# Reordering a recurrence's preparation and moving weighted one-hot columns from VectorE to GpSimd in a two-layer kernel

## The chip, the cores and the metric

The kernel runs on one core of one Trainium2 chip, as one launch. The metric is device time in microseconds (us), the median of three runs. A core has a matrix engine (TensorE, PE in the rows; PEld is its weight load), VectorE (DVE), ScalarE (ACT), GpSimd (POOL) and SyncE (SP, which issues the DMAs). Each engine works through its own list of instructions in order; an instruction that waits for a semaphore holds everything behind it on its engine.

## What is computed

Two layers over x of shape 2 x 1024 x 128, each of the form x + mixer(norm(x)) + memory(norm(x)).

```
# layer 0: a state-space recurrence in both directions, plus a product-key memory
xc, z = split(rmsnorm(x) @ inproj.T);  xc = silu(causal_conv(xc))
xdbl  = xc @ xproj.T;  dt = softplus(xdbl[:R] @ dtw.T + dtb);  B, C = rest of xdbl
h = exp(dt*A)*h + (dt*xc)*B;   y = h . C      (per time step)
out = (y + xc*D) * silu(z) @ outproj.T
# memory: top 8 of 64 x 64 key sums, per token and head; softmax weights over the 8
o = gelu(x . key_in[idx]) * softmax(scores);   sum of o * key_out[idx]
# layer 1: a gated linear recurrence, plus 4 usable experts with the top 2 chosen
xh = sqrt(1-s^2) * (x @ W_x + b);  gx, ga = sigmoid(xh @ W_g + b);  a = ga * s
h = a*h + sqrt(1-a^2) * gx*xh      (per time step);   (dx + h @ W_o + b_o) / 2
y = sum over experts  w_e * (silu(x @ w1) * (x @ w3)) @ w2
```

## The kernel before

The program runs four parts in order. A part is a block: all engines meet at its end.

**Prepare** (`mamba_prepare`, 0 to about 157 us). There are four units u = 0 to 3 (two sequences, two directions); a unit has two halves h of 128 channels, each tile 128 x 1024. TensorE works through the list `jobs`: `xc` and `z` (input projections), `xd` (the 96-row projection), `dt`, `bt` (transposes of B) and `uT` (transposes of dt*xc). Job i uses PSUM region i % 4 and waits until job i-4 has been read. In the list, `xd` of unit u-1 stands ahead of `xc` of unit u, and `dt` of unit u-1 behind it. ScalarE, for unit v = u-1: copies `xd` (line 221), takes Abs and Relu of `dt` (230, 231), Exp (234), copies `uT` of an older unit (238), takes Ln (244), and then SiLU of unit u's `xc` and `z` (248, 251). VectorE runs the convolution of unit u (318, 321: four taps per half, reading PSUM) and then the softplus steps of unit u-1 (333, 337, 342, 346). GpSimd makes `u_t` = dt*xc (189), and the convolution of unit u waits for `u_t` of unit u-2, whose buffers it takes over. SyncE stores xc, C and dt to HBM.

**Core** (`mamba_core`, 157 to about 487 us): the 128 scans. The change does not touch it.

**Memory and second layer** (`memory_and_second_layer`). A start-up (487 to about 600 us) finishes layer 0 and prepares the first chunk; then four chunks j of 512 tokens follow. In a chunk: TensorE's `scatter(j)` multiplies, token by token, the one-hot rows `rone` with the weighted one-hot columns `cw` (256 pairs of tokens, 16 banks k of 16); VectorE adds the two halves of each bank (`total`, line 1099), GpSimd multiplies them with the GELU values (`products`, 848); `mixed` contracts with key_out; VectorE normalizes; then `xh`, the gates and the experts' hidden tiles follow. There are 22 hidden tiles per chunk in two halves of 11 (`hidden`: TensorE line 1471, ScalarE SiLU 909 and copy 910, GpSimd multiplies 840); ScalarE may start tile i only when GpSimd has finished tile i-2. After each 11 tiles, `outputs` follow on TensorE.

VectorE meanwhile prepares the next chunk n = j+1: `select`, `indices`, `columns` (1158, the unweighted columns `cone`), `rows` (1158, 16 instructions), `weighted` (1178 and 1186); and for n2 = j+2 the top-8 searches `find` (1031, 1038) and `all_cells` (1044 to 1055). The columns are multiplied by two halves of a weight: VectorE does tokens 0 to 127 in four instructions (1186), GpSimd tokens 128 to 255 in four (859), after its hidden tiles. The layer-1 recurrence is split: `gated` (1223) ahead of `rows`, and `recur` (1227 to 1238) after `weighted`; its buffers `xh`, `gx`, `ga`, `root` lie in `ev` and `sm`, which the scatter uses too. ScalarE makes its Square and Sqrt (943, 945) after the first 11 hidden tiles. The tail of VectorE's chunk is `gate`, `add_up` 0 and 1, `find` 0 to 2, `add_up` 2, `find` 3, `all_cells`, `add_up` 3, `finish`, and then `total` of the next chunk.

Of the kernel before, what the change touches and what calls it, by code (L numbers as in the profile page):

```python
# [11 lines left out]
ALU = mybir.AluOpType  # L12
# [3 lines left out]
P = 128  # L16
# [28 lines left out]
def mamba_prepare(nc, io, t, m):  # L45
# [4 lines left out]
    with ExitStack() as ctx:  # L50
# [3 lines left out]
        def sem(name):  # L54
# [35 lines left out]
        abs_ok, e_ok, s_ok, ln_ok, dt_ok, u_ok, ulast_ok = (  # L90
            sem(n) for n in ("abs_ok", "e_ok", "s_ok", "ln_ok", "dt_ok", "u_ok", "ulast_ok"))
# [10 lines left out]
        for u in range(UNITS + 2):  # L102
# [33 lines left out]
        with nc.Block() as block:  # L136
            @block.sync
            def _(sp):
# [6 lines left out]
                for u in range(UNITS + 1):  # L145
                    if u >= 1:
                        sp.wait_ge(xd_ok, u)
                        sp.dma_start(io["scr_c"][u - 1], xd[R + NS:XD, (u - 1) % 2, :]).then_inc(cs_ok[u - 1], 16)
                    if u < UNITS:
                        sp.wait_ge(xc_ok, 2 * u + 2)  # L150
                        for h in range(HV):
                            sp.dma_start(io["scr_xc"][u, h], xc[:, u % 2, h, :]).then_inc(xcs_ok[u], 16)
                    if u >= 1:
# [39 lines left out]
            def _(act):  # L193
# [17 lines left out]
                for u in range(UNITS + 2):  # L211
                    v = u - 1
                    back = 1 <= u <= UNITS
                    if back:
                        d = v % DIRS
                        i0 = 2 * v
                        act.wait_ge(mm_ok, at["xd", v, 0] + 1)
                        if v >= 2:
                            act.wait_ge(mm_ok, at["bt", v - 2, 0] + 1)
                            act.wait_ge(cs_ok[v - 2], 16)  # L220
                        nc.scalar.activation(xd[:, v % 2, :], reg[at["xd", v, 0] % 4][0:XD, :], ACT.Copy).then_inc(xd_ok, 1)
                        for h in range(HV):
                            ps = reg[at["dt", v, h] % 4]
                            act.wait_ge(mm_ok, at["dt", v, h] + 1)
                            if v >= 1:
                                act.wait_ge(dt_ok, i0)
                            if v >= 2:
                                wait_u(act, v - 2, 1)
                                act.wait_ge(dts_ok[v - 2], 16 * HV)
                            nc.scalar.activation(e_t[:, h], ps[:], ACT.Abs, bias=dtb[:, d, h:h + 1]).then_inc(abs_ok, 1)  # L230
                            nc.scalar.activation(dt_t[:, v % 2, h], ps[:], ACT.Relu, bias=dtb[:, d, h:h + 1]).then_inc(pre_ok, 1)
                        for h in range(HV):
                            act.wait_ge(abs_ok, i0 + h + 1)
                            nc.scalar.activation(e_t[:, h], e_t[:, h], ACT.Exp, scale=-1.0).then_inc(e_ok, 1)
                    if u >= 2:
                        for h in range(HV):
                            act.wait_ge(mm_ok, at["uT", u - 2, h] + 1)
                            nc.scalar.activation(m["uT"][:, u - 2, :, h * P:(h + 1) * P],
                                                 reg[at["uT", u - 2, h] % 4][:].rearrange("t (n e) -> t n e", e=P),
                                                 ACT.Copy).then_inc(uT_ok, 1)  # L240
                    if back:
                        for h in range(HV):
                            act.wait_ge(rest_ok, i0 + h + 1)
                            nc.scalar.activation(s_t[:, h], s_t[:, h], ACT.Ln).then_inc(ln_ok, 1)
                    if u < UNITS:
                        for h in range(HV):
                            act.wait_ge(conv_ok, 2 * u + h + 1)
                            nc.scalar.activation(xc[:, u % 2, h, :], xc[:, u % 2, h, :], ACT.Silu).then_inc(xc_ok, 1)
                        for h in range(HV):
                            act.wait_ge(mm_ok, at["z", u, h] + 1)  # L250
                            nc.scalar.activation(m["zs"][:, u, h, :], reg[at["z", u, h] % 4][:], ACT.Silu).then_inc(z_ok, 1)
                    if back:
                        act.wait_ge(mm_ok, at["bt", v, 0] + 1)
                        bt = reg[at["bt", v, 0] % 4][:, 0:LB * 2 * NS].rearrange("t (n r) -> t n r", r=2 * NS)
# [1459 lines left out]
```

## Time and profile before

| what | value |
|---|---|
| median of three runs | 1060.81 us (1058.37 to 1060.85) |
| the profiled execution's own time | 1060.22 us |
| its span, first to last instruction | 1058.4 us |
| busy: TensorE, VectorE, ScalarE, GpSimd | 80%, 78%, 59%, 51% of the span |
| mean granted TensorE clock | 0.911 of 2.4 GHz |

The busy shares are averages over parts that have different limits, so no engine is the bound of the whole. What an edit is worth has to be read from the part in which it lies: from what ends each wait there.

### The profile page before, as it was taken

Reading aid. Unit: us, or ns where it says so; the run is one execution under the profiler, and the core shown is the slowest. Engines: PE = TensorE matmul, PEld = TensorE weight load, DVE = VectorE, ACT = ScalarE, POOL = GpSimd, SP = SyncE. Lnnn points to the kernel's source line nnn. Section 1 sums busy time; section 2 is a strip of 40 time slices with the busy share of each in tenths; the row PEclk is TensorE's granted clock in tenths of the full one; section 3 lists DMA queues with packets and bytes.
Section 4 is the critical chain, followed back from the end, with each engine's and each line's share of the span. In section 5 each row is a group of like instructions: output and inputs, shape, how many; then the busy total and the mean of one; then the engine's idle time right before and its main releaser. Section 6 shows DMA issues by size and latency. Waiting matters only on the chain.

```text
span 1058.4 us, 14051 instructions
## 1 busy us (share of the span) xinstructions
PE 851.2 (80%) x4736; PEld 499.3 (47%) x4736; DVE 825.2 (78%) x2202; ACT 628.3 (59%) x1120; POOL 534.6 (51%) x314
## 2 busy tenths in 40 slices
PE   2677737988988888897353389997999799987998
PEld 2223324444444444444251364666465665575566
DVE  5466647999999999995999979996898879931021
ACT  4367769999999999981432146423554246422452
POOL 0022206999998998992001326554176508471432
PEclk9888867999999999997777699998899999997799
DMA  2125214325326234205110000000000000000000
GB/s 76 42 80 161 82 43 125 94 61 135 84 71 194 77 76 104 61 20 198 59 41 11 2 1 1 1 2 23 1 1 0 24 1 1 0 23 1 0 1 11
DMA packets 22529, 52.60 MB, mean 50 GB/s; under 512 B 3918, under 2 KB 10993, under 8 KB 22073
## 3 DMA queue, kind: packets, MB, share of 16 engines
q1 hardware_dynamic: 22457, 51.71, 16.9%
q8 instruction: 37, 0.61, 0.2%
q14 instruction: 35, 0.29, 0.1%
HBM read 40.95 MB, written 10.75 MB: 49 GB/s over the span
## 4 chain that ended last, share of the span: by engine, by line
PE 27%; DVE 21%; POOL 2%; ACT 2%; issue 1%; DVEq 0%; ACTq 0%
PE hps L1471 5%; DVE wide L1158 4%; PE sps L1471 4%; DVE i L1038 4%; PE yps L1462 3%; PE sim L1490 2%; PE yps L1490 2%; DVE s L1031 2%; POOL hid L840 2%; PE sps L1453 1%; DVE sm L1099 1%; PE sps L1429 1%; DVE sc L1074 1%; ACT ev L888 1%; PE yps L1488 1%
## 5 line engine op out<-in xcount | busy, mean ns | idle before, releaser
L631 POOL TENSOR_TENSOR hc<-hst,cb 128x1024 f32<-128x1024 f32 x128 | 300.1, 2374 | 50.7 <-DVE hst L593 49.5
L593 DVE TENSOR_TENSOR_SCAN hst<-dA,dbx 128x1024 f32<-128x1024 f32 x128 | 286.1, 2272 | 7.9 <-ACT dA L575 5.2
L840 POOL TENSOR_TENSOR hid<-hid,h 128x512 f32<-128x512 f32 x88 | 140.1, 1603 | 197.9 <-ACT h L910 197.3
L564 ACT ACTIVATE prod<-wide,BT 128x256 f32<-128x256 f32 x442 | 188.9, 497 | 3.1 <-PE dbx L513 2.7
L513 PEld LDWEIGHTS dbx<-ident,prod 128*128 128x128 f32 x1024 | 112.6, 143 | 147.8 <-DVE hst L593 91.2
L513 PE MATMUL dbx<-ident,prod 128*128 128x128 f32 x1024 | 142.3, 283 | 41.2 <-DVE hst L593 26.9
L575 ACT ACTIVATE dA<-dtr,Au 128x1024 f32<-128x1024 f32 x128 | 145.6, 1139 | 1.1 <-DVE hst L593 1.0
L537 PE MATMUL yps<-hc,red 128*64 128x512 f32 x512 | 139.2, 624 | 3.5 <-POOL hc L631 3.5
L1158 DVE TENSOR_TENSOR wide<-ecell,iota_r 128x2048 f16<-128x2048 f16 x64 | 104.1, 1698 | 0.0
L1471 PE MATMUL hps<-x2T,w 128*128 128x512 f32 x176 | 87.0, 618 | 1.0 <-ACT h L910 0.9
L1471 PE MATMUL sps<-x2T,w 128*128 128x512 f32 x176 | 84.2, 601 | 0.7 <-ACT h L910 0.7
L859 POOL TENSOR_TENSOR cw<-cw,wp 128x1024 f16<-128x1024 f16 x16 | 30.7, 1948 | 90.0 <-DVE cw L1186 90.0
L189 POOL TENSOR_TENSOR u_t<-dt_t,xc 128x1024 f32<-128x1024 f32 x6 | 16.7, 2803 | 112.2 <-DVE dt_t L346 112.2
L888 ACT ACTIVATE ev<-sps 128x256 f32<-128x256 f32 x64 | 24.6, 384 | 81.5 <-PE sps L1453 79.8
L848 POOL TENSOR_TENSOR gg<-sm,gg 128x256 f32<-128x256 f32 x64 | 45.5, 728 | 50.7 <-DVE sm L1099 50.7
L1453 PE MATMUL sps<-cw,wide 128*128 128x32 f16 x1024 | 41.4, 200 | 28.0 <-DVE sm L1099 27.8
L909 ACT ACTIVATE hid<-sps 128x512 f32<-128x512 f32 x44 | 26.3, 597 | 62.0 <-PE sps L1471 53.0
L1471 PEld LDWEIGHTS hps<-x2T,w 128*128 128x128 f32 x176 | 33.6, 196 | 44.7 <-issue 31.3
L1471 PEld LDWEIGHTS sps<-x2T,w 128*128 128x128 f32 x176 | 33.4, 194 | 44.0 <-issue 30.7
L909 ACT ACTIVATE hid<-hps 128x512 f32<-128x512 f32 x44 | 26.3, 599 | 46.4 <-PE hps L1471 36.3
L1453 PEld LDWEIGHTS sps<-cw,wide 128*128 128x128 f16 x1024 | 36.2, 102 | 34.3 <-DVE sm L1099 31.9
L1490 PE MATMUL yps<-w,hid 128*128 128x128 f32 x320 | 44.2, 285 | 0.0
(246 smaller groups left out, 1418.0 us busy)
## 6 DMA issues: line engine op xcount, KB each, us to landing
cb<-scr_c SPq DMA_DIRECT2D x64, 256.0 KB, 4.0
dtr<-scr_dt SPq DMA_DIRECT2D x32, 256.0 KB, 5.7
scr_xc<-xc SPq DMA_DIRECT2D x8, 512.0 KB, 3.6
scr_dt<-dt_t SPq DMA_DIRECT2D x8, 512.0 KB, 4.6
xch<-scr_xc SPq DMA_DIRECT2D x8, 512.0 KB, 4.7
w<-w_dram SPq DMA_DIRECT2D x1, 2816.0 KB
w<-w_dram SPq DMA_DIRECT2D x1, 1408.0 KB
wide<-wq_dram SPq DMA_DIRECT2D x1, 1024.0 KB, 6.3
```

What stands on the lines that cost most here:

```text
L513: last = nc.tensor.transpose(dbx[k % 2][:, n * P:(n + 1) * P], prod[:, g % NP, n, q].rearrange("t i e -> t (i e)"), t["ident"][:])
L537: last = nc.tensor.matmul(yps[q // 2][E64 * j:E64 * j + E64, cols], m["red"][:], hc[:, (k + j) % NHC, cols], start=False, stop=(p == NPAIR ...
L564: ins = nc.scalar.activation(out, u_, ACT.Copy, scale=b_)
L575: nc.scalar.activation(dA[:, k % NA], m["dtr"][:, q], ACT.Exp, scale=m["Au"][:, u, QE * p + q:QE * p + q + 1]).then_inc(dA_ok, 1)
L593: nc.vector.tensor_tensor_scan(hst[:, k % NH], dA[:, k % NA], dbx[k % 2][:], 0.0, ALU.mult, ALU.add).then_inc(scan_ok, 1)
L631: nc.gpsimd.tensor_tensor(hc[:, k % NHC], hst[:, k % NH], cb[:, g % NC_], ALU.mult).then_inc(hc_ok, 1)
L840: nc.gpsimd.tensor_tensor(h, h, h3[:, i % 2], ALU.mult).then_inc(hid_ok, 1)
L909: nc.scalar.activation(hid[:, i % TILES], hbank[i % 2][0], ACT.Silu)
L1158: return nc.vector.tensor_tensor(out, idx[:, t0:t1, None, :].to_broadcast([P, t1 - t0, half, 2]), iota_r[:, 0:cols].rearrange("p (c x) -> ...
L1453: last = nc.tensor.matmul(sps[k % 2][:, :, :, :, s].rearrange("r w b c -> r (w b c)"), rone[:, tok], cw[:, tok].rearrange("p w c -> p (w c ...
L1471: ins = nc.tensor.matmul(hbank[i % 2][w], w13[:, w, p, k * P:(k + 1) * P], x2T[:], start=True, stop=True)
L1490: last = nc.tensor.matmul(ybank[q][:, g], hid[:, k, blk], w2[:, p, k], start=False, stop=(k == tile0 + FULL - 1))
```

## The change

In prepare, the job list gets another order: both `xc` jobs of unit u come first (with the older `uT` between them from u = 3 on), and `xd`, `dt`, `z` and `bt` of unit u-1 follow as one run. `xc` jobs have PSUM regions 0 and 1 to themselves; all others alternate between 2 and 3. ScalarE's order becomes: SiLU of `xc` of unit u, Ln of unit u-1, `uT` of unit u-2, then `xd`, Abs, Relu, Exp, `z` and `bt` of unit u itself. The difference of the softplus goes to `s_t` instead of `e_t`.

In the second layer, the recurrence's buffers move into hidden tiles 7 to 10; VectorE does the whole `recur` (with `gated`'s multiply) ahead of `rows`; ScalarE does Square and Sqrt ahead of the hidden tiles, and waits for the recurrence's result before hidden tile 7. VectorE's four column multiplies go; GpSimd does all eight, and announces each portion of 64 tokens; TensorE's scatter waits for the four portions one after the other.

```diff
-            jobs += [("xd", u - 1, 0)] * back
-            jobs += [("xc", u, 0), ("xc", u, 1)] * front
-            jobs += [("dt", u - 1, 0), ("dt", u - 1, 1)] * back
-            if u >= 2:
-                jobs += [("uT", u - 2, 0), ("uT", u - 2, 1)]
-            jobs += [("z", u, 0), ("z", u, 1)] * front
-            jobs += [("bt", u - 1, 0)] * back
+            jobs += [("xc", u, 0)] * front
+            if u >= 3:
+                jobs += [("uT", u - 3, 0), ("uT", u - 3, 1)]
+            jobs += [("xc", u, 1)] * front
+            jobs += [("xd", u - 1, 0), ("dt", u - 1, 0), ("dt", u - 1, 1)] * back
+            jobs += [("z", u - 1, 0), ("z", u - 1, 1), ("bt", u - 1, 0)] * back
...
+        for job in jobs:
+            if job[0] == "xc":
+                bank[job] = job[2]
+            else:
+                bank[job] = 2 + turn % 2
+                turn += 1
+            older[job] = held.get(bank[job])
+            held[bank[job]] = job
...
-        xh = root = ev[:].rearrange("r a b c s -> r (a b c s)")
-        gx, ga = (sm[:, 2 * k:2 * k + 2].rearrange("r a b c s -> r (a b c s)") for k in range(2))
+        xh, gx, ga, root = (hid[:, LRU_TILE + k] for k in range(4))
...
@@ GpSimd: weighted @@
-                    for t0 in range(P, PAIRS * P, WPIECE):
+                    for t0 in range(0, PAIRS * P, WPIECE):
...
-                    last.then_inc(late_ok, 1)
+                        last.then_inc(late_ok, 1)
...
@@ ScalarE: hidden and chunk @@
+                        if i == LRU_TILE:
+                            act.wait_ge(h_ok, j + 1)
...
+                    nc.scalar.activation(root, ga, ACT.Square, scale=a_col[:, 0:1]).then_inc(sq_ok, 1)
+                    act.wait_ge(sq_ok, j + 1)
+                    nc.scalar.activation(root, root, ACT.Sqrt, scale=-1.0, bias=1.0).then_inc(root_ok, 1)
                     hidden(j, 0, EARLY)
...
@@ VectorE: weighted and chunk @@
-                    for t0 in range(0, P, WPIECE):
-                            last = nc.vector.tensor_tensor(out, one, w, ALU.mult)
...
-                    gated(j)
+                    recur(j, link, after)
                     if n is not None:
                         rows(0, PAIRS * P)
-                        weighted(n, made)
-                    recur(j, link, after)
+                        weighted(n)
                     gate(j, link, after)
...
@@ TensorE: scatter @@
-                        if k == BANKS:
-                            pe.wait_ge(late_ok, j + 1)
+                        if k % (WPIECE // SLOTS) == 0:
+                            pe.wait_ge(late_ok, PAIRS * P // WPIECE * j + k * SLOTS // WPIECE + 1)
```

## Rows read from the trace of the kernel before

**Rows 1.** Busy time by stretch: start:end length, engines' busy us (instructions), clock, DMA.
```profile
0.00:157.40 157.40, 92.97 (x256) 44.81 (x256) 92.78 (x143) 89.65 (x117) 17.92 (x15) 0.83 0.25 81
```

**Rows 2.** Timeline of prepare, softplus of unit 1 to that of 2: start us, us.
```profile
96.81 2.35 DVE L346 TENSOR_TENSOR dt_t<-dt_t,e_t 128x1024 f32<-128x1024 f32 x2
98.11 5.57 POOL L189 TENSOR_TENSOR u_t<-dt_t,xc 128x1024 f32<-128x1024 f32 x2 [23.36 <-DVE dt_t L346]
...
104.22 1.02 ACT L221 ACTIVATE xd<-prep_ps 96x1024 f32<-96x1024 f32 x1 [3.53 <-PE prep_ps L401]
...
106.04 1.34 DVE L318 TENSOR_SCALAR xc<-prep_ps,convw,convb 128x1024 f32<-128x1024 f32 x1 [6.87 <-PE prep_ps L398]
107.42 3.92 DVE L321 SCALAR_TENSOR_TENSOR xc<-prep_ps,convw,xc 128x1023 f32<-128x1023 f32 x3
...
109.56 1.11 ACT L230 ACTIVATE e_t<-prep_ps,dtb 128x1024 f32<-128x1024 f32 x1 [4.33 <-PE prep_ps L404]
...
124.15 2.35 DVE L346 TENSOR_TENSOR dt_t<-dt_t,e_t 128x1024 f32<-128x1024 f32 x2
```

**Rows 3.** Groups of prepare by form, ScalarE: busy us, mean ns of one.
```profile
L231 ACT ACTIVATE dt_t<-prep_ps,dtb 128x1024 f32<-128x1024 f32 x8 | 8.9, 1115 | 0.0
...
L234 ACT ACT_TABLE_LOAD x4 | 5.1, 1283 | 0.1
```

**Rows 4.** Timeline of prepare, TensorE alone, unit 2.
```profile
98.84 5.34 PE L401 MATMUL prep_ps<-xc,xpw 128*96 128x512 f32 x8 [2.75 <-ACT xc L248]
...
107.55 3.70 PE L404 MATMUL prep_ps<-xd,dtw 64*128 64x512 f32 x8
```

**Rows 5.** Timeline of prepare's last steps, VectorE and ScalarE.
```profile
150.99 2.35 DVE L351 TENSOR_TENSOR u_t<-dt_t,xc 128x1024 f32<-128x1024 f32 x2
...
156.04 1.02 ACT L238 ACTIVATE wide<-prep_ps 128x1024 f32<-128x1024 f32 x1 [0.68 <-PE prep_ps L384]
```

**Rows 6.** Timeline of the start-up's end, VectorE, GpSimd and TensorE.
```profile
575.01 2.50 DVE L1186 TENSOR_TENSOR cw<-cw,wp 128x1024 f16<-128x1024 f16 x4
...
577.60 7.94 POOL L859 TENSOR_TENSOR cw<-cw,wp 128x1024 f16<-128x1024 f16 x4 [90.04 <-DVE cw L1186]
...
600.89 4.65 PE L1453 MATMUL sps<-cw,wide 128*128 128x32 f16 x80 [12.65 <-DVE sm L1099]
```

**Rows 7.** Timeline of chunk 0, GpSimd, VectorE and TensorE.
```profile
645.92 21.15 POOL L840 TENSOR_TENSOR hid<-hid,h 128x512 f32<-128x512 f32 x10 [0.40 <-ACT h L910]
...
648.20 27.89 DVE L1158 TENSOR_TENSOR wide<-ecell,iota_r 128x2048 f16<-128x2048 f16 x16
...
689.54 1.13 DVE L1275 TENSOR_TENSOR xw<-pick 128x16 f32<-128x16 f32 x1
...
694.84 1.88 PE L1422 MATMUL hps<-weff,xb 128*128 128x512 f32 x4
...
697.43 7.58 POOL L859 TENSOR_TENSOR cw<-cw,wp 128x1024 f16<-128x1024 f16 x4
...
697.51 0.13 DVE L1022 COPY mark<-off 128x1 f32<-128x1 f32 x1
...
712.71 0.43 DVE L1055 TENSOR_TENSOR cand<-s,s 128x256 f32<-128x256 f32 x1
```

**Rows 8.** Timeline of chunk 1's tail, VectorE and GpSimd.
```profile
814.89 0.15 DVE L1022 COPY mark<-off 128x1 f32<-128x1 f32 x1 [2.90 <-PE hps L1422]
...
816.42 7.58 POOL L859 TENSOR_TENSOR cw<-cw,wp 128x1024 f16<-128x1024 f16 x4
...
830.11 0.42 DVE L1055 TENSOR_TENSOR cand<-s,s 128x256 f32<-128x256 f32 x1
```

**Rows 9.** Timeline from chunk 2 to chunk 3, GpSimd and TensorE.
```profile
929.38 7.58 POOL L859 TENSOR_TENSOR cw<-cw,wp 128x1024 f16<-128x1024 f16 x4
...
943.14 1.42 POOL L848 TENSOR_TENSOR gg<-sm,gg 128x256 f32<-128x256 f32 x2 [6.18 <-DVE sm L1099]
...
955.62 9.04 PE L1462 MATMUL yps<-ko,gg 128*128 128x128 f32 x64 [1.95 <-POOL gg L848]
```

More of the change, by code:

```diff
@@ L211, in _ @@
                 for u in range(UNITS + 2):
[L212 to L244, printed above, removed]
                     if u < UNITS:
@@ new lines, in _ @@
+                    if u >= 2:
+                        for h in range(HV):
+                            job = ("uT", u - 2, h)
+                            act.wait_ge(mm_ok, at[job] + 1)
+                            nc.scalar.activation(m["uT"][:, u - 2, :, h * P:(h + 1) * P],
+                                                 reg[bank[job]][:].rearrange("t (n e) -> t n e", e=P), ACT.Copy).then_inc(uT_ok, 1)
+                    if u < UNITS:
+                        d = u % DIRS
+                        job = ("xd", u, 0)
+                        act.wait_ge(mm_ok, at[job] + 1)
+                        if u >= 2:
+                            act.wait_ge(mm_ok, at["bt", u - 2, 0] + 1)
+                            act.wait_ge(cs_ok[u - 2], 16)
+                        nc.scalar.activation(xd[:, u % 2, :], reg[bank[job]][0:XD, :], ACT.Copy).then_inc(xd_ok, 1)
+                        for h in range(HV):
+                            job = ("dt", u, h)
+                            act.wait_ge(mm_ok, at[job] + 1)
+                            if u >= 1:
+                                act.wait_ge(sub_ok, 2 * (u - 1) + h + 1)
+                            if u >= 2:
+                                wait_u(act, u - 2, 1)
+                                act.wait_ge(dts_ok[u - 2], 16 * HV)
+                            nc.scalar.activation(e_t[:, h], reg[bank[job]][:], ACT.Abs, bias=dtb[:, d, h:h + 1]).then_inc(abs_ok, 1)
+                            nc.scalar.activation(dt_t[:, u % 2, h], reg[bank[job]][:], ACT.Relu, bias=dtb[:, d, h:h + 1]).then_inc(pre_ok, 1)
+                        for h in range(HV):
+                            act.wait_ge(abs_ok, 2 * u + h + 1)
+                            nc.scalar.activation(e_t[:, h], e_t[:, h], ACT.Exp, scale=-1.0).then_inc(e_ok, 1)
+                        for h in range(HV):
+                            job = ("z", u, h)
+                            act.wait_ge(mm_ok, at[job] + 1)
+                            nc.scalar.activation(m["zs"][:, u, h, :], reg[bank[job]][:], ACT.Silu).then_inc(z_ok, 1)
+                        job = ("bt", u, 0)
+                        act.wait_ge(mm_ok, at[job] + 1)
+                        bt = reg[bank[job]][:, 0:LB * 2 * NS].rearrange("t (n r) -> t n r", r=2 * NS)
+                        nc.scalar.activation(m["BT"][:, u], bt[:, :, 0:NS], ACT.Copy).then_inc(bt_ok, 1)
@@ L371, in _ @@
                 pe.wait_ge(inw_ok, DIRS)
-                for i, job in enumerate(jobs):
+                for job in jobs:
                     kind, u, h = job
                     b, d = u // DIRS, u % DIRS
-                    if i >= 4:
-                        wait_drained(pe, jobs[i - 4])
+                    out = reg[bank[job]]
+                    if older[job]:
+                        wait_drained(pe, older[job])
                     if kind == "xd":
@@ L383, in _ @@
                         for n in range(LB):
-                            last = nc.tensor.transpose(reg[i % 4][:, n * P:(n + 1) * P], u_t[:, u % 2, h, n * P:(n + 1) * P], t["ident"][:])
+                            last = nc.tensor.transpose(out[:, n * P:(n + 1) * P], u_t[:, u % 2, h, n * P:(n + 1) * P], t["ident"][:])
                         last.then_inc(mm_ok, 1)
@@ L660 @@
 EARLY = 3
+LRU_TILE = TILES - 4
 RPIECE = 16
@@ L1172, in rows, with weighted @@
                         one_hot(rone, RR, rb, t0, t0 + RPIECE)
-                def weighted(n, made):
-                    link, after = links(n, step_ok, PER, made)
+                def weighted(n):
                     dve.wait_ge(hi_ok, 2 * n + 2)
-                    link(nc.vector.tensor_tensor(wp[:, 1], wr[:, :, None].to_broadcast([P, PAIRS * P, 2]), wp[:, 0], ALU.subtract))
-                    after()
-                    for t0 in range(0, P, WPIECE):
-                        span = slice(t0, t0 + WPIECE)
-                        for part in range(WPARTS):
-                            out, half = halves(cw[:, span, part], 2 * CC)
-                            one, _ = halves(cone[:, span], 2 * CC)
-                            w = wp[:, part, span, None, :].to_broadcast([P, WPIECE, half, 2])
-                            last = nc.vector.tensor_tensor(out, one, w, ALU.mult)
-                    last.then_inc(hot_ok, 1)
+                    nc.vector.tensor_tensor(wp[:, 1], wr[:, :, None].to_broadcast([P, PAIRS * P, 2]), wp[:, 0], ALU.subtract).then_inc(hot_ok, 1)
                 def normed(j, link, after):
```

48 lines of the change are left out of this document (20 added, 28 removed).

## The prediction

> **What bounds the kernel now.** I read the table by stretch first, then the chain that ended last, and then the timeline of each place that the edits touch, engine by engine. In prepare no engine is busy for more than 60% of 157 us [rows 1], so its length is made of waits. One period, from one unit's softplus to the next, takes 27.3 us (96.81 to 124.15), and the reader can see the waits hand over: VectorE ends at 99.2, GpSimd's `u_t` at 103.7, yet the next convolution starts only at 106.04, because its `xc` product stands behind `xd` on TensorE; and ScalarE, after `xd`, waits 4.33 us for `dt`, because `xc` stands ahead of that one [rows 2]. In the start-up VectorE is the chain: TensorE waits 12.65 us for its first sum [rows 6]. In the chunks TensorE is the chain for most of the time. At the tail of chunk 0 VectorE is behind: it starts its second search at 697.51, 1.6 us after the product for it (first of the pair at 694.84) can have ended [rows 7]. At the tail of chunk 1 VectorE waits 2.90 us for that product [rows 8]. From there on, searches and candidate cells on VectorE set when the next chunk's sums begin. Chunk 2 has no searches, and there GpSimd's products end last ahead of `mixed` [rows 9].
>
> **Prepare.** The same instructions in another order, so only waits can change. I work out a schedule from these durations: a convolution half is 1.34 + 3.92 = 5.2 us, 10.4 a unit; the two subtracts or adds 2.35 a pair, the first two softplus steps 3.7 together; a pass of ScalarE over one half 1.0 to 1.1, a table load 1.28; `u_t` 2.8 a half [rows 2, 3]; `xd` 5.34 as it mostly ran, one `dt` half 3.70 / 2 = 1.9 [rows 4].
>
> VectorE's period in the new order is 10.4 + 3.7 + 4.7 = 18.8 us, plus the wait for `u_t`, whose second half ends 4.5 us after the last add (99.16 to 103.68) [rows 2]: 23.3. That wait was hidden behind TensorE's lateness and is what is late next. ScalarE's period: SiLU of `xc` 2.0, Ln 1.3 + 2.0, `uT` 2.0, `xd` 1.0, Abs and Relu 4.2, Exp 1.3 + 2.0, `z` 1.3 + 2.0, `bt` 0.3, in all 19.4; plus the wait for `xd`, which cannot start before the first `uT` copy has freed its PSUM region (5.3 less the second copy, 4.4), plus 2.0 for the first `dt`: 25.8. If TensorE is at its higher clock, `xd` takes some 3.5 (eight products, as the two halves of `dt` are in 3.70), and the period is 23.9 [rows 4].
>
> Unit 0 gains nothing: `z` and the next SiLU now stand ahead of Ln in ScalarE's queue, so its `dt` comes about 3 us later, at 73.3, and `u_t` at 77.7; the next convolution starts then, about when it did. From there: convolution ends at 88.2, adds of unit 1 end at 96.6 (99.2 before), `u_t` at 101.1, the convolution starts there (106.04 before) and ends at 111.5. ScalarE is free of `bt` only at 112.7, so adds of unit 2 end at 121.8 (126.5 before). The last unit has no convolution, and ScalarE's queue alone sets it: `uT` copy 119.0, `xd` product to 124.4, its copy and `dt` to 127.5, Abs and Relu to 131.7, Exp to 135.0, `z` and `bt` to 138.5, Ln to 141.8, adds to 145.6. Before, the last `u_t` started at 150.99 and the last `uT` copy ended at 157.06, 6.1 later [rows 5]; now at 151.6. The gain is 5.4 us. If unit 2's `xd` is slow too it is 3.5; if unit 3's is fast, 7.3. The stores move past `xd` in SyncE's queue; each is wanted a whole unit later, so nothing for them.
>
> **Start-up.** VectorE's four column multiplies go, 2.4 us straight off its queue, and everything behind it (searches of chunk 1, first sums) comes earlier by that. GpSimd's eight take 2 x 7.94 = 15.9 us from about 575 on [rows 6] and end near 591; the first scatter needs no more than portion 0 (there by 579) before the first sum, near 598, since two banks are all that it may run ahead. Gain 2.4; nothing on the other side.
>
> **GpSimd for VectorE.** Four such multiplies cost VectorE 2.50 us and GpSimd 7.94 or, with less traffic, 7.58 [rows 6, 7]: 3.1 times as much. The Trainium skill (GPSIMD Engine Reference, section "Engine selection") advises against GpSimd for elementwise work, as about 2 times slower with two inputs; this case's ratio is worse, and with 2 a chunk's eight would take 10 us instead of 15.2, none of the collisions below would happen, and the gain would be 3.4 us larger. I go by the rows.
>
> **Chunk 0.** The recurrence goes ahead of `rows`. While `rows` runs, both engines slow each other: ten GpSimd tiles take 21.15 us and 16 rows 27.89 [rows 7]. Moving the recurrence up shifts this overlap to later tiles, when GpSimd falls behind less; against it stand ScalarE's Square, Sqrt and a table load ahead of the first tile, 2.6 us (two passes over half a tile, and 1.28), which I count as lying mostly in its wait for TensorE's first tile. Net for TensorE's first 11 tiles: 0.6 earlier. VectorE has 2.6 us less to do and is on time for its second search, which then starts with the end of TensorE's product, at 694.24 + 1.88 / 2 + 0.1 = 695.3, instead of at 697.51. The first candidate cell follows 15.2 us later (697.51 to 712.71), at 710.5. But GpSimd now works on columns until 696.8 + 2 x 7.58 = 712.0.
>
> Does that hold VectorE? The searches read PSUM and were not slowed by such multiplies (697.51 to 712.71 with them, 814.89 to 830.11 with them as well) [rows 7, 8]. The cells read two tensors in SBUF, and no row shows them beside a column multiply. The nearest row is `xw`, also of that kind: 16 elements a partition in 1.13 us, beside GpSimd's tiles [rows 7]. So the bounds are no delay and a wait until GpSimd's last multiply ends; I take the second. By the Trainium skill (SBUF — State Buffer, section "SBUF: two separate sides") the port pair that the two engines share is locked for a whole instruction, also against VectorE instructions with two SBUF inputs, and the loser waits; by it chunk 0 would start its cells at 712.0, without it at 710.5. The row of `xw` agrees. Gain in chunk 0: 712.71 - 712.0 = 0.7, with bounds 2.2 and -0.3.
>
> **Chunk 1.** TensorE is the chain, so what VectorE saves does not count; the first 11 tiles gain 0.3. Cells would start at 829.8, but GpSimd multiplies until 816.1 + 15.2 = 831.3, where they started at 830.11 [rows 8]: 1.2 lost, with bounds 0.3 gained and 1.4 lost.
>
> **Chunk 2.** Tiles gain 0.6. GpSimd's columns end at 928.8 + 15.2 = 944.0, and its products began at 943.14 [rows 9], now wanted at 942.5. Starting 1.5 late, it gains 0.14 per pair (1.42 against a pace of 12.48 / 8 = 1.56), 1.1 over eight, so `mixed` starts 0.4 later than it could: 0.2 gained, between 0.6 and -0.9. The waits for portions cost nothing here: portion 3 is there at 944, and its bank comes at about 951. **Chunk 3** makes no columns or rows; Square and Sqrt fit into ScalarE's wait for TensorE, and the chain stays TensorE's: 0.
>
> **Sum**, against the profiled execution's 1060.22 us (0.06% below the median of 1060.81): 5.4 + 2.4 + 0.7 - 1.2 + 0.2 = 7.5 less, 1052.7 us.
>
> **The rivals.**
> - *No collision.* If the cells and products do not wait for GpSimd, chunks 0 to 2 give 2.2 + 0.3 + 0.6 = 3.1, and the time is 1060.2 - 5.4 - 2.4 - 3.1 = 1049.3. For it: searches run beside the multiplies untouched. Against it: `xw` [rows 7]. Chance 0.2.
> - *Prepare gives nothing.* ScalarE's period of 25.8 is only 1.5 under the old 27.3. If each of three periods has 1.5 us more of hand-overs than I count, and `xd` stays slow, only the start-up's 2.4 less a net 0.3 in the chunks is left: 1058.1. Chance 0.22.
> - *Slower: the recurrence holds the hidden tiles.* ScalarE's tile 7 now waits for the recurrence. Its six instructions start at about 646.5, ahead of where `rows` started (648.20), and GpSimd reaches tile 7 at about 645.9 + 6 x 2.1 = 658.6 [rows 7], so ScalarE must start it by 657. I expect the recurrence at about 654. If each of the six waits for a tile of GpSimd and a stalled tile holds both, at 2.1 x 2, it ends at 671.7: TensorE loses 14 us, in three chunks up to 42. It decides the sign from an end after 657 + (7.5 + 3.2) / 3 = 660.6 on; with 6 us lost in each chunk the time is 1052.7 + 18 = 1071. Against it: the same small instructions took 1.1 us each beside tiles [rows 7], so six take some 7. Chance 0.06.
>
> **How the numbers follow.** The forecast has 0.52. About 0.3% (3.2 us) is what a measurement of this kernel can tell from no change. The forecast's own bounds add to 1048.0 to 1057.0, and TensorE's clock, half in some stretches, may fall differently after every shift (2 us either way). The range reaches from the first rival to just past the second: 1047 to 1059. Faster by over 0.3% means under 1057.6: nearly all of the forecast (0.48), all of the first rival, a third of the second (0.08): 0.76. Within: the rest of the second and a little of the others, 0.17. Slower: 0.07.
>
> **What the profile after would show.** Prepare ending near 152, with each convolution starting right after `u_t`, and ScalarE without a gap of 4.3 between `xd` and Abs; first sums of chunk 0 earlier by 7.8 in all; eight column multiplies of 1.9; cells stretched in the tails of chunks 0 and 1; `h_ok` ahead of tile 7. The prediction is wrong if ScalarE's period in prepare stays above 26, if VectorE stands in the cells for more than 2 us, or if ScalarE waits for the recurrence.

## The result and the profile after

The changed kernel takes 1053.68 us (median of 3 runs, 1052.96 to 1054.3) against 1060.81: a ratio of 0.994, with a 95% interval of 0.9916 to 0.9964. Measured again in ten runs beside 22 of the kernel before it was 1053.94 against 1058.57, 0.9958 (0.9942 to 0.9975). The two agree: it is faster, by 0.4 to 0.6%, and by the second interval at least by 0.25%. Runs of one kernel spread by some 5 us (1055.81 to 1061.08 for the kernel before in the second set), so terms of one or two us are read from the traces and not from medians. The profiled execution took 1053.68 us, its span 1051.8 against 1058.4, so 6.6 us are to be found in the trace.

Where they come from is read by following the same instruction in both traces: the last `uT` copy, `wp` of the start-up, the first sums of each chunk, the product `mixed` of chunk 3, the end.

| stretch | before, us | after, us | change | forecast |
|---|---|---|---|---|
| prepare, to the end of the last `uT` copy | 157.06 | 152.23 | -4.8 | -5.4 |
| from there to the start-up's `wp` | 417.24 | 418.88 | +1.6 | 0 |
| `wp` to the first sums of chunk 0 | 26.11 | 23.61 | -2.5 | -2.4 |
| chunk 0, first sums to first sums | 115.95 | 115.99 | 0.0 | -0.7 |
| chunk 1 | 117.40 | 116.02 | -1.4 | +1.2 |
| chunk 2 | 108.88 | 109.28 | +0.4 | -0.2 |
| chunk 3, to the end | 115.76 | 115.79 | 0.0 | 0.0 |
| sum | 1058.40 | 1051.80 | -6.6 | -7.5 |

The total came out near the forecast; three of its terms did not, and one stretch that had no term moved too.

**Prepare.** Timeline of the changed kernel's prepare (start us, us, engine, line, tiles, count, and in brackets the idle time before with what ended it), against [rows 2, 4, 5]:

```profile
95.71 5.56 POOL L196 TENSOR_TENSOR u_t<-dt_t,xc 128x1024 f32<-128x1024 f32 x2 [17.74 <-DVE dt_t L354]
...
100.96 1.11 ACT L249 ACTIVATE e_t<-prep_ps,dtb 128x1024 f32<-128x1024 f32 x1 [2.13 <-PE prep_ps L412]
101.37 1.34 DVE L324 TENSOR_SCALAR xc<-prep_ps,convw,convb 128x1024 f32<-128x1024 f32 x1 [4.60 <-issue]
...
118.34 6.40 PE L409 MATMUL prep_ps<-xc,xpw 128*96 128x512 f32 x8 [2.88 <-ACT wide L231]
...
151.21 1.02 ACT L231 ACTIVATE wide<-prep_ps 128x1024 f32<-128x1024 f32 x1 [0.68 <-PE prep_ps L393]
```

The convolution of unit 3 starts at 101.37, 0.1 us after the last of GpSimd's `u_t` (95.71 + 5.56), not at 106.04 behind TensorE; ScalarE's wait ahead of Abs is 2.13 instead of 4.33. Unit 3's `xd` took 6.40 us, at a granted clock of 0.57, most of it at TensorE's lower level.

**Start-up.** Timeline of the changed kernel, against [rows 6]:

```profile
571.88 15.49 POOL L866 TENSOR_TENSOR cw<-cw,wp 128x1024 f16<-128x1024 f16 x8 [89.11 <-DVE wp L1186]
...
595.20 3.68 PE L1447 MATMUL sps<-cw,wide 128*128 128x32 f16 x64 [12.50 <-DVE sm L1108]
```

GpSimd's eight multiplies end at 587.4, VectorE goes straight on, and TensorE's wait for the first sum ends 5.7 us earlier than before. Between prepare and here 1.6 us were lost. They lie in one group of 32 small products; timeline of TensorE, first the kernel before, then the changed one:

```profile
487.20 5.44 PE L1569 MATMUL yps<-wide 128*128 128x32 f32 x32 [1.81 <-PEq L451]
```

```profile
482.41 7.00 PE L1563 MATMUL yps<-wide 128*128 128x32 f32 x32 [1.82 <-PEq L459]
```

The same 32 instructions are 1.56 us longer. The table by stretch gives the reason (the clock is the last column but two): it was granted 0.66 before, 0.50 now, that is the lower of TensorE's two levels (1.2 of 2.4 GHz) all the way.

```profile
487.20:492.70 5.50, 5.44 (x32) 5.30 (x32) 3.74 (x16) 3.49 (x5) 0.36 (x3) 0.66 0.73 203
```

```profile
482.40:489.50 7.10, 7.00 (x32) 6.88 (x32) 3.73 (x16) 3.53 (x5) 0.37 (x3) 0.50 0.79 234
```

**Chunk 0.** Timeline of the changed kernel from the early recurrence to the first cell, VectorE, ScalarE, TensorE and GpSimd, against [rows 7]:

```profile
638.01 0.60 ACT L918 ACTIVATE hid<-hps 128x512 f32<-128x512 f32 x1
639.15 1.98 PE L1465 MATMUL hps<-x2T,w 128*128 128x512 f32 x4 [0.32 <-ACT h L919]
639.56 1.23 DVE L1221 TENSOR_TENSOR carry<-hT,follows 128x1 f32<-128x1 f32 x1
...
645.65 1.22 DVE L1233 TENSOR_TENSOR_SCAN hT<-hid 128x512 f32<-128x512 f32 x1
650.26 0.60 ACT L918 ACTIVATE hid<-sps 128x512 f32<-128x512 f32 x1 [1.13 <-POOL hid L847]
...
690.02 0.15 DVE L1031 COPY mark<-off 128x1 f32<-128x1 f32 x1 [5.18 <-PE hps L1416]
691.54 15.13 POOL L866 TENSOR_TENSOR cw<-cw,wp 128x1024 f16<-128x1024 f16 x8
704.72 2.09 DVE L1053 TENSOR_SCALAR i<-i 128x256 f32<-128x256 uint32 x1
706.74 0.28 DVE L1054 CAST i<-i 128x256 f32<-128x256 uint32 x1
707.05 0.43 DVE L1064 TENSOR_TENSOR cand<-s,s 128x256 f32<-128x256 f32 x1
```

The recurrence ends at 646.87, and ScalarE's tile 7 at 650.26 waits for GpSimd, not for it. VectorE now has 5.18 us to spare ahead of its second search and starts it 95.30 us after the chunk's first sum (690.02 - 594.72) instead of 97.10 (697.51 - 600.41): 1.80 gained. At 704.72 the first instruction behind the searches, which turns the found positions into numbers (L1053), takes 2.09 us where it took 0.29 in the kernel before:

```profile
712.18 0.29 DVE L1044 TENSOR_SCALAR i<-i 128x256 f32<-128x256 uint32 x1
```

It ends when GpSimd's eighth multiply ends (691.54 + 15.13 = 706.67): 1.80 lost again. The cells behind it run at their usual 0.43.

**Chunk 1** is 1.4 us shorter. TensorE's hidden tiles, kernel before and changed kernel:

```profile
757.80 3.62 PE L1471 MATMUL hps<-x2T,w 128*128 128x512 f32 x4
761.22 2.27 PE L1471 MATMUL sps<-x2T,w 128*128 128x512 f32 x4
```

```profile
751.25 1.88 PE L1465 MATMUL hps<-x2T,w 128*128 128x512 f32 x4
...
820.74 2.10 DVE L1053 TENSOR_SCALAR i<-i 128x256 f32<-128x256 uint32 x1
```

In the kernel before TensorE's clock had fallen towards its lower level over the first tiles here (0.63 granted from 756 to 764), with no wait of the engine since 743.7; now it has not (1.00 from 750 to 758). The hold of VectorE is there in this chunk too, 2.10 us. Its second search now starts 95.33 us after the chunk's first sum instead of 98.53, 3.2 earlier, and the hold takes 1.8 of that back. Chunks 0 and 1 now have the same length, 115.99 and 116.02, and it is that of the old chunk 0. With the chunks as they were before, experiment 6 has chunk 1 at 115.89 as well: what it gained is the clock, and no edit of the chunks shows in the time.

**Chunk 2**, GpSimd, against [rows 9]: its products begin when the columns end and run without a gap, 11.13 us for sixteen, and `mixed` of chunk 3 starts 13.0 us after the chunk's first sum, as before. The 0.4 us that chunk 2 is longer lie in its scatter: from its first sum to its `mixed` it takes 14.19 us at a granted clock of 0.87, before 13.78 at 0.99.

```profile
922.75 15.13 POOL L866 TENSOR_TENSOR cw<-cw,wp 128x1024 f16<-128x1024 f16 x8
937.83 11.13 POOL L855 TENSOR_TENSOR gg<-sm,gg 128x256 f32<-128x256 f32 x16
```

### The profile page after: what moved, and what is told of

It is laid out like the page before. It is cut to its first block, busy times and chain, and to the rows that moved or that the text cites. A ratio compares the mean times of both kernels' runs of the same rounds, so it can differ in the third digit from the quotient of the medians.

```text
span 1051.8 us, 14060 instructions
## 1 busy us (share of the span) xinstructions
PE 853.3 (81%) x4736; PEld 502.9 (48%) x4736; DVE 808.5 (77%) x2186; ACT 630.8 (60%) x1121; POOL 560.6 (53%) x330
## 4 chain that ended last, share of the span: by engine, by line
PE 28%; DVE 16%; POOL 5%; ACT 5%; issue 1%; ACTq 0%; DVEq 0%
PE hps L1465 6%; PE sps L1465 5%; DVE i L1047 4%; PE yps L1456 3%; PE sim L1484 2%; PE yps L1484 2%; DVE s L1040 2%; POOL hid L847 2%; DVE wide L1167 2%; POOL gg L855 1%; POOL cw L866 1%; PE sps L1423 1%; DVE sm L1108 1%; PE sps L1447 1%; DVE sc L1083 1%; PE yps L1482 1%
## 5 line engine op out<-in xcount | busy, mean ns | idle before, releaser
L847 POOL TENSOR_TENSOR hid<-hid,h 128x512 f32<-128x512 f32 x88 | 136.2, 1559 | 198.0 <-ACT h L919 198.0
L572 ACT ACTIVATE prod<-wide,BT 128x256 f32<-128x256 f32 x442 | 191.8, 518 | 3.5 <-PE dbx L521 3.1
L583 ACT ACTIVATE dA<-dtr,Au 128x1024 f32<-128x1024 f32 x128 | 148.3, 1160 | 1.0 <-DVE hst L601 1.0
L866 POOL TENSOR_TENSOR cw<-cw,wp 128x1024 f16<-128x1024 f16 x32 | 60.9, 1940 | 89.1 <-DVE wp L1186 89.1
L1167 DVE TENSOR_TENSOR wide<-ecell,iota_r 128x2048 f16<-128x2048 f16 x64 | 95.3, 1563 | 0.0
L406 PE MATMUL prep_ps<-rT,inw 128*128 128x512 f32 x64 | 37.6, 727 | 11.2 <-DVE xc L327 6.8
```

Of the source, the lines that this page charges most:

```text
L572: ins = nc.scalar.activation(out, u_, ACT.Copy, scale=b_)
L583: nc.scalar.activation(dA[:, k % NA], m["dtr"][:, q], ACT.Exp, scale=m["Au"][:, u, QE * p + q:QE * p + q + 1]).then_inc(dA_ok, 1)
L847: nc.gpsimd.tensor_tensor(h, h, h3[:, i % 2], ALU.mult).then_inc(hid_ok, 1)
L866: last = nc.gpsimd.tensor_tensor(out, one, w, ALU.mult)
L1167: return nc.vector.tensor_tensor(out, idx[:, t0:t1, None, :].to_broadcast([P, t1 - t0, half, 2]), iota_r[:, 0:cols].rearrange("p (c x) -> ...
```

## Experiments

Two theories had to be told apart. **Hold:** in the chunks the early recurrence does win time, and GpSimd's four more multiplies take it back at the tail by holding VectorE. **Rivals:** the tail is TensorE's in any case, so VectorE's time is worth nothing there; or TensorE's clock, not the edits, makes the differences. In the tables below "to the second search" and "chunk" are measured from the first sum of chunk 0.

**1. Prepare alone** (the kernel before with the new job order, banks and ScalarE order; nothing of the second layer).

> The kernel before with the new order of prepare alone; the second layer is as it was. Theory (the parts add up): the last uT copy ends 4.8 us earlier (152.2 instead of 157.06), and that gain reaches the end, less what TensorE's clock does with the shift. 1060.2 - 4.8 = 1055.4 us; 1056.9 if the 32 small products of the start-up run at half clock as in the changed kernel (7.00 us instead of 5.44), 1054.0 if chunk 1's stretch at half clock (757.80 to 763) goes away, as it did there. Rival (the gain of prepare is lost again in the core, whose engines are full): 1059 to 1060.

Measured: 1056.84 us (12 runs) against 1058.51, ratio 0.9973 (0.9959 to 0.9988). In its profile the last `uT` copy ends at 151.92, the 32 small products take 7.01, chunk 1 keeps its stretch at the lower clock (117.58), and the execution takes 1056.73: the second of the numbers expected. In the traces the gain of prepare passes through the core unharmed, and 1.6 of it goes at the 32 products. The medians alone allow a gain of 1.3 to 4.3 us, which still leaves out the rival.

**2. The second layer alone** (all other edits, old prepare).

> The kernel before with all edits of the second layer and the old prepare. Theory (start-up gives 2.4 and the chunks nothing, since the hold at their tails gives back what the searches win): 1060.2 - 2.4 = 1057.8 us, and 1056.4 if the half clock of chunk 1 goes away. Rival (the chunks lose as was forecast, 1.2 in chunk 1, against 0.7 and 0.2): 1058.1, with cells stretched in chunk 1's tail and none of the clock's change. The profile decides: length from first sum to first sum near 116.0 in chunks 0 and 1 by the theory.

Measured: 1056.01 us (12 runs), ratio 0.9966 (0.9951 to 0.9981). Chunks 0 and 1 are 115.95 and 116.00, with 2.08 us for the held instruction in both; the 32 products take 5.46, as before. It agrees with the theory, the clock's gain in chunk 1 included (1056.4). The two ratios multiply to 0.9939 (the change: 0.994 and 0.9958), so within their intervals the parts add up. It also shows how far a term can be trusted: with the very same prepare its last copy ends at 155.20, not 157.06.

**3. VectorE takes four multiplies back in the chunks**, GpSimd keeps all eight of the start-up.

Abridged:

```
 def weighted(n):                       # VectorE
     wp[:, 1] = ...                     .then_inc(hot_ok, 1)
+    if n == 0: return
+    dve.wait_ge(hot_ok, n + 1)
+    for t0 in range(0, VECTOR, WPIECE):        # VECTOR = P
+        for part in range(WPARTS): multiply
+    last.then_inc(half_ok, 1)
 # GpSimd: range(VECTOR if n else 0, PAIRS * P, WPIECE)
 # TensorE: portions below VECTOR wait for half_ok, the others for late_ok
```

> The changed kernel, but from chunk 0 on VectorE makes four of the eight column multiplies again (2.5 us), in its wait of 5.18 us ahead of the second search; the start-up's eight stay with GpSimd. Theory (GpSimd's multiplies, running until 706.7, hold VectorE's first instruction after the searches by 1.8 us in chunks 0 and 1): GpSimd ends near 699, that instruction takes 0.29 instead of 2.09, and each of the two chunks is 1.8 shorter: 1053.7 - 3.6 = 1050.1 us. Rival 1 (TensorE sets the tails in any case): 1053.7, the chunks at 116.0. Rival 2 (the 2.5 us make VectorE late for the second search again): 1054 to 1055.

Measured: 1046.22 us (6 runs), ratio 0.9885 (0.9862 to 0.9908): 3.9 us better than the theory. Timeline of its chunk 0:

```profile
672.08 5.60 DVE L1198 TENSOR_TENSOR cw<-cw,wp 128x1024 f16<-128x1024 f16 x4
...
689.43 0.13 DVE L1033 COPY mark<-off 128x1 f32<-128x1 f32 x1
...
690.50 7.57 POOL L868 TENSOR_TENSOR cw<-cw,wp 128x1024 f16<-128x1024 f16 x4
...
704.12 0.29 DVE L1055 TENSOR_SCALAR i<-i 128x256 f32<-128x256 uint32 x1
...
722.33 7.41 PE L1474 MATMUL yps<-ko,gg 128*128 128x128 f32 x64 [1.74 <-POOL gg L857]
```

GpSimd ends at 698.1, ahead of the end of the searches (704.1), and the instruction takes 0.29 again. The four multiplies themselves were held by GpSimd's tiles (5.60 instead of 2.50), which cost the second search 0.65 us (95.95). Chunk 0 is 1.2 us shorter. Chunks 1 and 2 are 3.0 and 1.8 shorter; in each of them 1.5 is the product behind the scatter, `mixed`, which runs in 7.41 us at the full clock where the changed kernel needed 8.89 and 8.91 at a granted 0.82. That part was not in the theory, nor was another: the 32 small products of the start-up took 4.97 us instead of 7.00. Without the clock's parts chunks 0 and 1 together gained 2.7 us, against 3.6 in the theory.

**4. Two multiplies back** (`VECTOR = P // 2`), and beside it the changed kernel once more.

> The changed kernel, but from chunk 0 on VectorE makes two of the eight column multiplies and GpSimd six. With four on VectorE they took 5.60 us beside GpSimd's tiles, and the second search started at 689.43, 0.5 us after its product. Theory (what counts is that GpSimd ends before the searches do, at 701.9 against 704.1): nothing is held, the second search is on time, and chunks 0 and 1 are each up to 0.5 us shorter than with four: 1045.5 us. Rival (the gain grows with the number of multiplies taken from GpSimd): half of the gain of four, 1049.9.

> The changed kernel itself, once more, beside the others of this set and the kernel before on one chip. All theories expect 1053 to 1054 us; the kernel before lies at 1057.5 or 1060.3 in single runs, so the ratio should be near 0.995. Its profile shows whether TensorE's stretches at half clock lie where they lay: 32 small products of the start-up in 7.0 us, the first product behind the scatter in 8.9 us, the hidden tiles of chunk 1 without one.

Measured: 1047.55 us (6 runs), 0.9902 (0.9883 to 0.9922); the changed kernel 1053.94, its profile as the first one had it (7.00, 8.87, chunk 1 at 115.97). With two multiplies:

```profile
689.28 0.15 DVE L1033 COPY mark<-off 128x1 f32<-128x1 f32 x1 [1.18 <-PE hps L1429]
...
690.81 11.36 POOL L868 TENSOR_TENSOR cw<-cw,wp 128x1024 f16<-128x1024 f16 x6
...
703.99 0.29 DVE L1055 TENSOR_SCALAR i<-i 128x256 f32<-128x256 uint32 x1
```

GpSimd ends at 702.2, before 703.99, and that is enough: nothing is held, the second search waits for TensorE again, and chunk 0 is 114.17, 1.8 under the changed kernel: the hold. In the profiles chunks 0 and 1 are 0.6 shorter than with four; the medians do not show it (1.3 us the other way, intervals overlapping). The median lies between the theory's 1045.5 and the rival's 1049.9 and does not decide between them. The trace does: two multiplies remove the whole hold, so the gain does not follow their number but whether GpSimd is done in time.

**5. What the held instruction waits for:** GpSimd's eight multiplies cut into sixteen of half the size.

> The changed kernel with GpSimd's eight column multiplies cut into sixteen of half the size; nothing else. It tells what the held instruction waits for. If it waits for the one multiply that runs: it takes at most 0.29 + 0.95 = 1.2 us, and the next instruction may wait as well. If it waits until GpSimd has no more multiplies: 2.1 us as before, in both chunks. The time is 1053.7 us in both cases, or some 0.5 more a chunk if sixteen starts take GpSimd longer than eight.

Measured: 1052.91 us, 0.9958 (0.9932 to 0.9983). Timeline:

```profile
691.56 16.23 POOL L868 TENSOR_TENSOR cw<-cw,wp 128x512 f16<-128x512 f16 x16
...
704.74 3.21 DVE L1055 TENSOR_SCALAR i<-i 128x256 f32<-128x256 uint32 x1
707.87 0.28 DVE L1056 CAST i<-i 128x256 f32<-128x256 uint32 x1
```

One piece takes 1.01 us; the instruction waits 3.2, over three pieces, until the last is done (707.79). So this conversion waits for the end of the series and not of one multiply. (In the changed kernel it meets only the last multiply, which starts at 704.73, so there the two can't be told apart.) It is not so for every instruction. In the start-up of the same run, where sixteen such pieces run from 572.55 to 589.16, an instruction with two inputs does get its turn:

```profile
572.99 1.01 DVE L1401 TENSOR_TENSOR coef<-a_col 128x1 f32<-128x1 f32 x1
```

It ends at 574.00, just behind the first piece (573.99), with the next piece already running (from 573.95). Why the one waits for a piece and the other for the series is not shown. Smaller pieces don't help, and as sixteen take 1.1 us longer, chunk 0 is 1.3 us longer (117.30). That the median is no higher is again `mixed`, 7.4 us in chunks 1 and 2.

**6. The recurrence back in its old place**, with new prepare, GpSimd's eight in the start-up, and four of eight on VectorE in the chunks.

> New prepare and all eight multiplies of the start-up on GpSimd, as in the changed kernel, but in the chunks everything as before: VectorE makes four of eight, the recurrence stands behind the rows. It differs from the run with four multiplies on VectorE (1046.2) in the recurrence's place alone. Theory (the early recurrence is worth 1.1 us in chunk 0 and up to 3 in chunk 1, TensorE's clock included): 1050 to 1052. Rival (the early recurrence is worth nothing, and all of the gain comes from the multiplies): 1046 to 1047. If prepare and start-up merely add to the kernel before: 1058.5 - 1.7 - 2.4 = 1054.4.

Measured: 1052.48 us (7 runs), 0.9954 (0.9936 to 0.9971). It is half a microsecond above the theory's range and far from the rival's 1046 to 1047. Chunk 0 of each profile (for the kernel before and the change, the profiles shown above), and a median from the sets in which the kernel before had 1058.5 and 1058.6:

| multiplies of VectorE, recurrence | to the second search | held instruction | chunk 0 | median |
|---|---|---|---|---|
| 4, late (before) | 97.10 | 0.29 | 115.95 | 1058.57 |
| 4, late (new prepare and start-up) | 96.88 | 0.29 | 115.76 | 1052.48 |
| 0, early (the change) | 95.30 | 2.09 | 115.99 | 1053.94 |
| 4, early | 95.95 | 0.29 | 114.82 | 1046.22 |
| 2, early | 95.28 | 0.29 | 114.17 | 1047.55 |

The early recurrence brings the second search forward by 0.9 to 1.6 us and that reaches the chunk's end only if GpSimd is done in time. Prepare and start-up without any edit of the chunks give as much as the whole change.

**7. Does TensorE's clock fall because it waits?** Ahead of the first sums TensorE is idle for 3.84 us, and behind the scatter `mixed` runs partly at the lower clock. Products whose results are overwritten (so nothing of the computation is left out) fill that wait. Abridged:

```
+    if k == 2 and j:                   # e9: j in (1, 2); e12: j == 0
+        pe.wait_ge(acc_ok, XE * j - 1)
+        for _ in range(FILL):          # 7; e9: 3; e12: 10
+            nc.tensor.matmul(yps, ident, xnT[:, 0:CH])
     if k >= 2: pe.wait_ge(sum_ok, SB * j + k - 1)
```

> The changed kernel, with seven products of 512 columns (0.43 us each, 3.0 us) put into the 3.84 us that TensorE waits for the first sum of chunks 1 to 3; their results are overwritten. Theory (TensorE's clock falls in the product behind the scatter because the engine waits ahead of it): that product takes 7.4 us in chunks 1 and 2 instead of 8.9, the time is 3.0 us less: 1050.6, less what chunk 3 gains. Rival (the fall follows from the scatter's own small products, not from the wait): 8.9 as before, and 1053.7.

Measured: 1060.09 us (12 runs), 1.0009 (0.9989 to 1.0029). Badly sized: seven take 6.25 us (two instructions each, 0.45), overrun the wait by 2.4, and chunk 3 has no such wait to hide them (its `mixed` starts 18.4 us after the first sum instead of 13.0). The profile is of the slowest run, 1064.7. `mixed` was 7.41 in chunk 1 and 9.04 in chunk 2: it tells nothing. With three:

> The changed kernel with three products of 512 columns, whose results are overwritten, in TensorE's wait of 3.84 us ahead of the first sums of chunks 1 and 2 only. The run with seven showed that one takes 0.89 us, so seven overran the wait by 2.4; three take 2.7. Theory (TensorE's clock falls because of that wait): the scatter and the product behind it run at the higher clock, 7.4 us instead of 8.9 in chunks 1 and 2, nothing else moves: 1053.9 - 3.0 = 1050.9 us. Rival (the clock falls from the scatter's small products, whatever stands ahead of them): 8.9 in both, 1053.9.

Measured: 1050.55 us (10 runs), 0.9931 (0.991 to 0.9952). The time is the theory's, but the profile refutes it:

```profile
706.90 2.82 PE L1445 MATMUL yps<-xnT,ident 128*128 128x512 f32 x6
710.89 1.11 PE L1452 MATMUL sps<-cw,wide 128*128 128x32 f16 x32 [1.17 <-DVE sm L1109]
...
724.21 9.04 PE L1461 MATMUL yps<-ko,gg 128*128 128x128 f32 x64 [1.82 <-POOL gg L856]
```

The wait is down to 1.17, the scatter has the full clock (1.00 instead of 0.87), and `mixed` takes 9.04 in chunks 1 and 2 (0.81 granted in chunk 1), as the rival expected: the fall has only moved from the scatter, where it costs 0.4 us (14.18 from the first sum to `mixed`, now 13.79), on to the product, where it costs more. Of the 3.7 us that its span is shorter than the changed kernel's, 2.85 lie in chunk 3 (112.94 instead of 115.79), where nothing was edited.

> The kernel with two multiplies on VectorE in the chunks, with ten products of 512 columns (0.89 us each, 8.9 us), whose results are overwritten, in TensorE's wait of 12.5 us ahead of the first sum of chunk 0. Theory (the clock falls because of that wait): the product behind chunk 0's scatter takes 7.4 us instead of 8.9, and the time is 1.5 less than with two multiplies: 1046.0 us. Rival: 8.9 as it was, 1047.5; or, if the products begin at half clock and overrun the wait, up to 3 us more.

Measured: 1048.29 us (6 runs, 1044.88 to 1055.03), 0.9896 (0.9867 to 0.9926). The profile is of the slowest run. `mixed` of chunk 0 takes 9.04, not 7.4; but the ten products, 8.83 us, left 4.00 us of the wait ahead of the first sum, as much as chunk 1 had to begin with, so this run does not test the theory:

```profile
581.55 8.83 PE L1457 MATMUL yps<-xnT,ident 128*128 128x512 f32 x20
594.39 1.37 PE L1469 MATMUL sps<-cw,wide 128*128 128x32 f16 x32 [4.00 <-DVE sm L1111]
```

In chunks 1 to 3 `mixed` took 7.41, and instead the first 11 hidden tiles of chunks 0 to 2 took 22.8 us where they took 20.3. What speaks against the theory is the run with three products: with 1.17 us of the wait left, `mixed` lost the clock all the same. That the wait brings the fall in the scatter is not excluded.

**8. ScalarE's Square and Sqrt behind the third hidden tile** (with two multiplies on VectorE).

> The kernel with two multiplies on VectorE in the chunks, with ScalarE's Square, Sqrt and their table loads moved behind the third hidden tile (as they were before the change, the tiles go first). It asks what they cost ahead of the first tile, where TensorE waited 0.3 us for ScalarE at its third tile. If they lie hidden there but for those 0.3 us, they cost more behind it: two table loads and two passes, 3.9 us, against a slack of some 0.5 us a tile, so TensorE's first 11 tiles take 20.3 - 0.3 + 2 to 3 = 22 to 23 us in chunks 0 to 2, and the time is some 6 us more, 1053. If they are exposed ahead of the tile (2.6 us, as the forecast's gain of 0.6 did not come), the tiles take about 19 and the time is 1045. The recurrence ends some 4 us later, at 650, when ScalarE needs its tile 7: if it waits there, that adds to it.

Measured: 1067.47 us (6 runs), 1.0076 (1.005 to 1.0103), some 20 us above experiment 4 and 14 above what was expected. TensorE in chunk 0:

```profile
646.34 3.78 PE L1483 MATMUL sps<-x2T,w 128*128 128x512 f32 x4 [3.62 <-ACT h L921]
649.91 2.82 PE L1483 MATMUL hps<-x2T,w 128*128 128x512 f32 x4
```

The 3.9 us of passes and table loads stop TensorE for 3.62, and the two tiles that follow run at a granted clock of 0.58 (645 to 653), 2.8 us more. First tile to last takes 25.6 instead of 20.3, so 5.3 more in each of chunks 0 to 2 where 2 to 3 were expected; chunk 3 is 2.7 longer as well, and `mixed` of chunks 1 and 2 was back at 9.04 and 8.98. The recurrence ended at 645.3, not 650, and held nobody. TensorE's first tile starts 40.6 us after the first sum here and 40.5 with Square and Sqrt ahead of it: there they do lie hidden, but for the 0.3 us that TensorE waits at its third tile.

## Why the prediction was right, and where it was wrong

The sum was right, 7.5 us forecast and 6.6 in the trace; its parts were right where waits were followed instruction by instruction, and wrong in the chunks, where errors of both signs cancelled; that the total came so near is in part luck.

*Prepare, -5.4 forecast, -4.8 measured.* The mechanism is the one worked out: `u_t` becomes what the convolution waits for (start 101.37, forecast 101.1), unit 0 gains nothing (`u_t` of unit 0 ends at 77.97, forecast 77.7), and ScalarE's queue sets the last unit (adds end at 146.25, forecast 145.6). What is missing is mostly unit 3's `xd`, taken as 5.4 (119.0 to 124.4), which took 6.40. One of the signs that the forecast named against itself did show: from one `bt` copy of ScalarE to the next it was 26.6 and 27.0 us (starts 85.30, 111.89, 138.87), above 26. The gain did not hang on it. By the ends of the adds (before 70.25, 99.17, 126.50, 151.07; after 73.47, 96.77, 121.17, 146.25) 3.2 us were lost up to unit 0, as forecast, 5.6 and 2.9 gained in the next two units, and 0.5 lost in the last. Over all profiles of this study the last copy ended between 150.5 and 153.4 in the new order (eleven) and at 155.2 and 157.1 in the old (two).

*Start-up, -2.4 forecast, -2.5 measured.* Experiment 2 shows it alone.

*From prepare to the start-up, 0 forecast, +1.6 measured.* No term stood for it: the clock at the 32 small products. The range had 2 us for the clock.

*Chunk 0, -0.7 forecast, 0.0 measured.* Three parts. The second search came 1.8 earlier (forecast 2.2 with the tiles). The first 11 hidden tiles, forecast 0.6 earlier, took 20.33 us in both kernels: TensorE waited 0.2 at each of the last two for GpSimd's pace before; now it waits 0.3 at the third, behind Square and Sqrt, and 0.2 at the last. The hold was forecast to begin at the cells, which read two tensors in SBUF, and to leave 0.7; it began two instructions earlier, at a conversion with one input, and ended with GpSimd's last multiply. VectorE stood for 1.8 us there, under the 2 that the forecast named as a sign against it. The bound "until GpSimd's last multiply ends" was right, and the search itself was untouched, as [rows 7, 8] had it. The Trainium skill (SBUF — State Buffer, section "SBUF: two separate sides") names VectorE instructions in a two-port mode beside those with two SBUF inputs as ones that the lock stops. That a one-input conversion of SBUF to SBUF is stopped (2.09 against 0.29 us) fits that, if it runs in such a mode, which no run here shows. The same section of the Trainium skill gives the lock to one engine for a whole instruction. `coef` in experiment 5, let go behind one piece, agrees; the conversion, 3.21 us against pieces of 1.01, waits for several, and for it the measurement decides.

*Chunk 1, +1.2 forecast, -1.4 measured: the step that failed.* The forecast set GpSimd's end, 831.3, against cells that would start at 829.8, and both came from a chunk whose tail was late for a reason of its own: TensorE had run its first tiles at the lower clock, so VectorE waited 2.90 us for its search [rows 8]. I took that lateness as TensorE's place on the chain, to stay. It went with the clock, and chunk 1 became a second chunk 0, hold included: 3.2 us earlier at the second search, 1.8 of them lost again.

*Chunk 2, -0.2 forecast, +0.4 measured.* GpSimd's products were not late, TensorE's tiles gained nothing here either, and the scatter lost 0.4 to the clock, for which there was no term.

*The rivals.* "No collision" is wrong for the change (2.09 and 2.10 us), and is what experiments 3 and 4 make true. "Prepare gives nothing" is wrong (experiment 1). "The recurrence holds the hidden tiles" is wrong: it took 7.3 us and ended 3.4 before tile 7, each instruction held once by GpSimd at most.

What stays open is what sets the place of TensorE's lower clock. In the profiles compared here the chunks have such stretches, and whether one falls on the scatter (up to 0.4 us), on `mixed` (1.5 us) or on the hidden tiles (2 to 3 us) changes with small shifts, and `mixed` loses the clock also with most of the wait ahead of the sums filled. Of the 7.5 us that experiment 3 gains on the change, 3.0 are this (7.41 for 8.89 and 8.91), and 2.0 more are the 32 products of the start-up. Open too is why the conversion is held for a series.

## What to carry to other kernels

Moving work to an engine that is off the chain is free only until it meets an instruction of a neighbour that it can hold: set the end of the moved series against the first instruction that it can hold, and move only as much as ends before it (here six of eight multiplies, not eight: 1047.6 instead of 1053.9 us). Before a stage's waits are used as terms, see whether the clock in that stage was the usual one, by comparing it with a like stage; a wait that a low clock made is not one that an edit has to remove. A total that comes out right says little: compare the terms.

## What the runs showed of the hardware

A conversion on VectorE was held for the rest of a back-to-back series of GpSimd's column multiplies, 3.2 us over pieces of 1.01, while an instruction with two inputs was held for one piece of such a series alone (1.01 us), and searches on PSUM (MAX8 1.66 us for 16) ran beside them unslowed. Between GpSimd's hidden tiles VectorE gets its turn too: in the changed kernel an instruction of the recurrence ran from 641.31 to 642.80, between tiles that ended at 642.52 and 643.93. The hold is not only a matter of the tail: four of VectorE's f16 multiplies took 5.60 us beside GpSimd's tiles and 2.50 with GpSimd idle [rows 6]. A stop of 3.62 us in TensorE's stream was followed by two tiles at a granted 0.58, so that eleven tiles took 5.3 us more; yet filling a wait of 3.84 us ahead of the scatter, but for 1.17, kept the clock up in the scatter (1.00 instead of 0.87) and not behind it (9.04 us for `mixed`).
